# Early-fusion layer on one core: the front part reordered so that group 0 of the tokens goes first on every engine

## The diff under test

Each engine's queue is put in another order: group 0 goes through all front steps first, and steps of groups 1 to 3 stand between the first steps of the pair pipeline, ahead of pair 0's turn in the loop. The patches of groups 0 and 1 are loaded ahead of the other inputs, small vectors come in one load, and weights are laid out so that a partition's bytes lie together; the load of `Wkv` is in two halves, keys and values. The token norm is two fused operations in place of four. The copies of the transposed keys of groups 0 and 1 move from ScalarE to VectorE, the product of the mean from GpSimd to VectorE, and the last token product is in two halves. The buffer of squares is its own, where it used to share `rows_sb`.

```diff
@@ SyncE
-            for g in range(GROUPS):
-                sp.dma_start(pat[:, g, :], patches[g * P:(g + 1) * P, :]).then_inc(ld_pat[g], 16)
-                if g == 0:
-                    sp.dma_start(ln1g_sb[:], ln1_g).then_inc(ld_rows[0], 16)
-                    sp.dma_start(ln1b_sb[:], ln1_b).then_inc(ld_rows[0], 16)
-                    sp.dma_start(tokW_sb[:], tokW.rearrange("(c p) n -> p c n", p=P)).then_inc(ld_tok, 16)
...
+            load_patches(0)
+            sp.dma_start(vec_sb[:], vec).then_inc(ld_vec, 16)
+            load_patches(1)
+            sp.dma_start(nullk[:].rearrange("r a d -> r (a d)"), null_k).then_inc(ld_misc, 16)
+            sp.dma_start(nullv[QB:QB + NULL, :], null_v).then_inc(ld_misc, 16)
+            load(tokW_sb, tokW, ld_tok)
+            load_patches(2)
+            load_patches(3)
+            load(rows_sb[:], rows, ld_rows)
+            load_txt(0)
+            load(Wr_sb, Wr, ld_sel)
...
+            load_txt(1)
+            load(Wq_sb[:], Wq, ld_qk)
+            kv = Wkv.rearrange("p (c n) -> p c n", c=DC)
+            sp.dma_start(Wkv_sb[:, :, 0:INNER], kv[:, :, 0:INNER]).then_inc(ld_qk, 16)
+            load_txt(2)
+            load_txt(3)
+            sp.dma_start(Wkv_sb[:, :, INNER:2 * INNER], kv[:, :, INNER:2 * INNER]).then_inc(ld_v, 16)
@@ GpSimd
+            patch_rstd(0)
+            patch_rstd(1)
...
+            token_rstd(0)
...
             for hh in range(2):
                 pair_bias(0, 0, hh)
-            inv_norms(0)
+            block_rstd(0)
+            token_rstd(1)
...
+            block_rstd(1)
+            token_rstd(2)
...
+            block_rstd(2)
+            inv_norms(0)
+            token_rstd(3)
+            block_rstd(3)
             inv_norms(1)
@@ VectorE
             def token_norm(g):
-                x = tk[:, g, :]
                 dve.wait_ge(t_rstd, 2 * g + 2)
-                nc.vector.tensor_scalar(x, x, t_mv[:, g, 0:1], t_rs[:, g:g + 1], ALU.subtract, ALU.mult).then_inc(t_out, 1)
-                dve.wait_ge(t_out, 4 * g + 1)
-                nc.vector.tensor_tensor(x, x, rows_sb[:, 1, :], ALU.mult).then_inc(t_out, 1)
-                dve.wait_ge(t_out, 4 * g + 2)
+                dve.wait_ge(t_out, 3 * g + 1)
                 for lo, tile in ((0, 0), (NPATCH, 1)):
-                    nc.vector.tensor_tensor(hid[lo:lo + NPATCH, TPG * g + tile, :], tk[lo:lo + NPATCH, g, :],
-                                            rows_sb[lo:lo + NPATCH, 2, :], ALU.add).then_inc(t_out, 1)
+                    rows = slice(lo, lo + NPATCH)
+                    nc.vector.scalar_tensor_tensor(out=hid[rows, TPG * g + tile, :], in0=tk[rows, g, :],
+                                                   scalar=t_rs[rows, g:g + 1], in1=rows_sb[rows, 2, :],
+                                                   op0=ALU.mult, op1=ALU.add).then_inc(t_out, 1)
...
-            for g in range(GROUPS + 2):
-                if g < GROUPS:
-                    token_stats(g)
-                if 0 < g <= GROUPS:
-                    token_norm(g - 1)
-                if g > 1:
-                    block_norm(g - 2)
...
+            token_stats(0)
+            token_center(0)
+            txt_stats(0)
+            token_norm(0)
+            token_stats(1)
+            token_center(1)
+            block_mean(0)
+            txt_stats(1)
+            block_norm(0)
+            token_norm(1)
+            token_stats(2)
+            keys_T(0)
+            token_center(2)
+            block_mean(1)
+            txt_stats(2)
+            block_norm(1)
+            token_norm(2)
             qk_norms(0)
+            dve.wait_ge(g_aT, 1)
+            operand_v(0)
+            token_stats(3)
+            token_center(3)
+            block_mean(2)
+            txt_stats(3)
+            block_norm(2)
             qk_scale(0, 0)
+            keys_T(1)
+            token_norm(3)
             qk_norms(1)
-            dve.wait_ge(g_T, 4 * GROUPS)
             row_min(0, 0, 0)
             row_min(0, 1, 0)
+            block_mean(3)
+            block_norm(3)
             qk_scale(1, 1)
@@ ScalarE
+            second_norm(0)
             ac.wait_ge(c_simp, 1)
             for c in range(DC):
-                nc.scalar.copy(simW[:, c, :], bank[c][:]).then_inc(c_simW, 1)
...
+                nc.scalar.copy(simW[:, c, :], bank[4 + c][:]).then_inc(c_simW, 1)
+            queries_T(0)
+            second_norm(1)
             for k in range(2):
                 raw(0, k, 0)
             squares(0, 0)
...
+            second_norm(2)
@@ TensorE
+            patches_T(0)
+            patches_T(1)
+            pe.wait_ge(ld_tok, 16)
+            tokens(0)
+            patches_T(2)
+            tokens(1)
+            patches_T(3)
+            tokens(2)
...
+            keys_T(0, (0, 1))
+            queries_T(0, (2, 3))
+            tokens(3, 0, PC // 2)
...
             project_qk(0, 0)
...
+            tokens(3, PC // 2, PC)
+            pe.wait_ge(a_raw, 2)
+            project_qk(0, 1)
+            pe.wait_ge(ld_v, 16)
             pe.wait_ge(g_slotv, 2)
             project_v(0, 0)
...
+            keys_T(1, (4, 5))
+            pe.wait_ge(t_bias, 3)
+            queries_T(1, (3, 6))
             qk_T(0, 0)
...
             project_qk(0, 2)
+            pe.wait_ge(t_bias, GROUPS)
+            pe.wait_ge(a_V, TPG + 1)
+            keys_T(2, (7, 2))
+            pe.wait_ge(g_aT, 4)
+            queries_T(2, (7, 2))
             qk_T(1, 1)
+            pe.wait_ge(g_xT, 6)
+            keys_T(3, (7, 2))
             pe.wait_ge(a_qT, 2)
             pe.wait_ge(a_kT, 2)
             project_qk(0, 3)
+            pe.wait_ge(g_aT, 6)
+            queries_T(3, (7, 2))
```

More of the change, by code:

```diff
@@ L35, with build_program @@
 BIG = 3.0e38
-def build_program(nc, patches, txt, ln1_g, ln1_b, tokW, tok_b, ln2_g, ln2_b, norm_g, norm_b, Wq, Wkv,
-                  q_scale, k_scale, null_k, null_v, Wout, WupT, WdownT, Wr, keysT, downT, upE, out):
+VEC_AT = (0, PC, 2 * PC, 2 * PC + DC, 2 * PC + 2 * DC, 2 * PC + 2 * DC + 2)
+VECS = VEC_AT[-1]
+def build_program(nc, patches, txt, vec, tokW, rows, Wq, Wkv, null_k, null_v, Wout, WupT, WdownT, Wr, keysT,
+                  downT, upE, out):
     fp32, fp16, u32 = mybir.dt.float32, mybir.dt.float16, mybir.dt.uint32
@@ L55, in sem @@
             return ctx.enter_context(nc.semaphore(name))
-        ln1g_sb = sb("ln1g_sb", [P, PC])
-        ln1b_sb = sb("ln1b_sb", [P, PC])
+        vec_sb = sb("vec_sb", [P, VECS])
+        ln1g_sb, ln1b_sb, ng_sb, nb_sb, qk_raw = (vec_sb[:, lo:hi] for lo, hi in zip(VEC_AT, VEC_AT[1:]))
         rows_sb = sb("rows_sb", [P, 3, DIM])
-        ng_sb = sb("ng_sb", [P, DC])
-        nb_sb = sb("nb_sb", [P, DC])
         Wup_sb = sb("Wup_sb", [P, DC, FF])
@@ L241, in _, with load_txt @@
[L241 to L246, removed]
+            def load_txt(g):
+                sp.dma_start(hid[NPATCH:P, TPG * g, :], txt[2 * g, 0:NPATCH, :]).then_inc(ld_txt[g], 16)
+                sp.dma_start(hid[0:NPATCH, TPG * g + 1, :], txt[2 * g, NPATCH:TXT, :]).then_inc(ld_txt[g], 16)
+                sp.dma_start(hid[:, TPG * g + 2, :], txt[2 * g + 1, :, :]).then_inc(ld_txt[g], 16)
@@ L247, in _ @@
+            load(rows_sb[:], rows, ld_rows)
+            load_txt(0)
+            load(Wr_sb, Wr, ld_sel)
+            sp.wait_ge(c_pool, 3)
             sp.dma_start(keyB[0:RN, :, 0:NKEY], keysT[0:RN]).then_inc(ld_sel, 16)
             sp.dma_start(keyB[RN:P, :, NKEY:P], keysT[RN:P]).then_inc(ld_sel, 16)
[L249 to L252, removed]
@@ L286, in _ @@
                                     pattern=[[-1, P]], channel_multiplier=1).then_inc(c_ident, 1)
-            nc.gpsimd.affine_select(out=ident16[:], in_=ident16[:], compare_op=ALU.not_equal, fill=1.0, base=0,
-                                    pattern=[[-1, P]], channel_multiplier=1).then_inc(c_spread, 1)
+            nc.gpsimd.memset(keyB, 0.0).then_inc(c_pool, 1)
+            nc.gpsimd.memset(spread[:], 0.0).then_inc(c_pool, 1)
+            pool.wait_ge(c_pool, 4)
             nc.gpsimd.affine_select(out=spread[0:NKEY], in_=spread[0:NKEY], compare_op=ALU.not_equal, fill=-1.0,
@@ L290, in _, with rstd @@
                                     base=0, pattern=[[0, EX], [-1, NKEY]], channel_multiplier=1).then_inc(c_spread, 1)
-            pool.wait_ge(c_spread, 2)
+            def rstd(var, dst, before, done, scale=1.0, eps=EPS):
+                pool.wait_ge(*before)
+                nc.gpsimd.tensor_scalar(dst, var, scale, eps, ALU.mult, ALU.add).then_inc(done[0], 1)
+                pool.wait_ge(done[0], done[1])
+                nc.gpsimd.tensor_tensor(dst, dst, half[:, 0:dst.shape[-1]], ALU.pow).then_inc(done[0], 1)
@@ new lines, in patch_rstd, with token_rstd, block_rstd @@
+            def patch_rstd(g):
+                rstd(p_mv[:, g, 1:2], p_rs[:, g:g + 1], (p_stats, 3 * g + 3), (p_rstd, 2 * g + 1))
+            def token_rstd(g):
```

(153 more changed lines are left out.)

166 lines of the change are left out of this document (70 added, 96 removed).

## The program it belongs to

```python
x = _layernorm(x.reshape(B, -1, PH * PW * C), ln1_g, ln1_b)     # 8 images, 64 patches of 768
x = jnp.einsum('bnd,de->bne', x, W) + b                          # tokens of 256
h = _layernorm(x, ln2_g, ln2_b)
h = jnp.concatenate([h, txt], axis=1)                            # 8 x 192 tokens
a = _layernorm(h)                                                # keys and values
xn = _layernorm(a) * norm_g + norm_b                             # queries
q, (k, v) = xn @ Wq, jnp.split(a @ Wkv, 2, axis=-1)              # 16 heads of 64
q, k = _l2norm(q) * q_scale, _l2norm(k) * k_scale                # null keys and values in front of k, v
attn = softmax(causal(q @ k.T * SCALE + slopes * bias))
h = h + (attn @ v) @ Wout
h = h + dense(_layernorm(h)) + experts(_layernorm(h))            # top-8 keys, 4 heads, 1024 experts
```

## Baseline

| what | before |
|---|---|
| median of 3 runs | 632.4 us (631.97 to 632.45) |
| the profiled execution's own time | 633.0 us |
| its span in the profile | 631.2 us |
| TensorE (PE) busy | 586.9 us, 93% |
| VectorE (DVE) busy | 532.2 us, 84% |
| ScalarE (ACT) busy | 445.8 us, 71% |
| GpSimd (POOL) busy | 382.1 us, 61% |
| granted TensorE clock, mean | 0.978 |

### Its profile

The page is one execution under the profiler, slowest core; times in us unless marked ns, Lnnn a source line. Parts: engine busy times, 40 slices in busy tenths (PEclk is TensorE's granted clock), DMA queues, the critical chain, the costliest instruction groups (busy, mean ns, idle before and its releaser), DMA issues.

```text
span 631.2 us, 14453 instructions
## 1 busy us (share of the span) xinstructions
PE 586.9 (93%) x4369; PEld 483.1 (77%) x4369; DVE 532.2 (84%) x1809; ACT 445.8 (71%) x1355; POOL 382.1 (61%) x454
## 2 busy tenths in 40 slices
PE   1958899999999999999998599999999999999897
PEld 1848799988888898888875277787777777777686
DVE  4483799989998899999877989999999999999881
ACT  1477798879888888888765755855765764774850
POOL 7285577666666776666624466566567467468450
PEclk9969999999999999999998889999999999999899
DMA  8940000000000000000002100100110111000000
GB/s 245 336 172 1 1 2 3 2 3 3 1 2 2 3 1 2 2 2 4 1 2 65 36 17 18 35 29 5 33 33 0 33 52 39 0 8 10 0 9 18
DMA packets 19295, 19.37 MB, mean 31 GB/s; under 512 B 2194, under 2 KB 17698, under 8 KB 18980
## 3 DMA queue, kind: packets, MB, share of 16 engines
q1 hardware_dynamic: 19236, 18.64, 8.8%
HBM read 12.87 MB, written 1.57 MB: 23 GB/s over the span
## 4 chain that ended last, share of the span: by engine, by line
PE 79%; DVE 11%; issue 3%; ACT 2%; POOL 2%; DMA 1%; SPq 0%; DVEq 0%; ACTq 0%; POOLq 0%
PE psum L1071 13%; PE psum L1161 6%; PE psum L1142 6%; PE psum L1277 6%; PE psum L1271 6%; PE psum L1092 6%; PE psum L1081 5%; PE psum L1251 5%; PE psum L1115 5%; PE psum L1102 5%; PE psum L1265 4%; PE psum L1155 3%; PE psum L1258 3%; PE psum L1126 3%; PE psum L1034 1%
## 5 line engine op out<-in xcount | busy, mean ns | idle before, releaser
L419 POOL TENSOR_TENSOR pxy<-epx 128x1024 f32<-128x1024 f32 x48 | 90.3, 1902 | 74.4 <-ACT epx L852 74.4
L366 POOL TENSOR_TENSOR pbias<-dist,slope 96x292 f32<-96x292 f32 x64 | 70.8, 1107 | 23.4 <-POOL kT L356 10.4
L351 POOL TENSOR_TENSOR rn<-rn,half 128x12 f32<-128x12 f32 x32 | 73.4, 2295 | 2.7
L729 DVE SCALAR_TENSOR_TENSOR wh<-psum,gsil 128x1024 f32<-128x1024 f32 x48 | 58.5, 1221 | 9.9 <-PE psum L1258 8.6
L1071 PE MATMUL psum<-Wq_sb,xnT_all 128*128 128x128 f32 x384 | 62.0, 284 | 1.8 <-ACT kT L827 1.8
L819 ACT ACTIVATE up_sb<-up_sb,rowmin 96x98 f32<-96x98 f32 (+1 forms) x128 | 51.7, 406 | 14.6 <-DVE rowmin L562 14.6
L819 ACT ACTIVATE S<-S,rowmin 96x98 f32<-96x98 f32 (+1 forms) x128 | 51.7, 407 | 10.8 <-DVE rowmin L562 10.7
L1071 PE MATMUL psum<-Wkv_sb,aT_all 128*128 128x128 f32 x384 | 58.9, 276 | 0.0
L713 DVE SCALAR_TENSOR_TENSOR pxy<-psum,rz,pxy 128x1024 f32<-128x1024 f32 x48 | 58.2, 1274 | 0.0
L428 POOL TENSOR_TENSOR wh<-wh 128x1024 f32<-128x1024 f32 x22 | 52.0, 2365 | 6.8 <-DVE wh L738 6.8
L1071 PEld LDWEIGHTS psum<-Wq_sb,xnT_all 128*128 128x128 f32 x384 | 50.9, 193 | 5.7 <-ACT qT L825 2.2
(11 more groups left out here) (154 smaller groups left out, 1536.9 us busy)
## 6 DMA issues: line engine op xcount, KB each, us to landing
oTs<-oT SPq DMA_DIRECT2D x8, 512.0 KB, 3.5
Wkv_sb<-Wkv SPq DMA_DIRECT2D x1, 2048.0 KB, 9.4
oT<-patches SPq DMA_DIRECT2D x4, 384.0 KB, 7.1
out<-hid SPq DMA_DIRECT2D x12, 128.0 KB, 1.7
Wq_sb<-Wq SPq DMA_DIRECT2D x1, 1024.0 KB, 4.9
Wout_sb<-Wout SPq DMA_DIRECT2D x1, 1024.0 KB, 11.6
Wup_sb<-WupT SPq DMA_DIRECT2D x1, 1024.0 KB, 13.5
down_sb<-downT SPq DMA_DIRECT2D x1, 1024.0 KB, 11.1
```

What stands on the lines that cost most here:

```text
L351: nc.gpsimd.tensor_tensor(rn[:], rn[:], half[:, 0:4 * TPG], ALU.pow).then_inc(a_rn, 1)
L366: nc.gpsimd.tensor_tensor(pbias[:, hh, :], dist[:], slope[:, bass.ds(m * 2 + hh, 1)].broadcast_to([QB, SC]), ALU.mult).then_inc(a_bias, 1)
L419: nc.gpsimd.tensor_tensor(pxy[:, h], e[:, h * EX:(h + 1) * EX].unsqueeze(2).broadcast_to([P, EX, NKEY]), e[:, RH * EX + h * NKEY:RH * EX + ...
L729: nc.vector.scalar_tensor_tensor(out=wh[:, h, :], in0=psum[:, at * 512:at * 512 + EXPERTS], scalar=0.0, in1=gsil[:, h].rearrange("p x y -> ...
```

## On the chip

The edit saved 1.8% of the run time.

The kernel after takes 621.1 us (median of 4 runs, 619.8 to 621.8) against 632.2 us for the kernel before in the same job. The ratio is 0.9821, with a 95% interval of 0.9805 to 0.9838: 1.8% faster, which is 11.3 us of the 632.4 us of before (the two medians alone lie 11.1 us apart).

The account below looks back on a forecast made before the run. The pair loop was taken as TensorE-bound and unchanged, the front ahead of it not. From 632.4 us, 21 saved before the first projection and 5 given back behind it made 616.4; predicted 616 us, between 609 and 623.

Parts of the forecast that it names:

- What the front gives up, the whole kernel gives up: Front ahead of the pair loop: time saved there was to shorten the whole kernel equally, as the loop stays the same.
- the first rstd: Front, GpSimd: with the two patch tiles loaded first, it was to reach this step about 4 us earlier.
- the first projection at 25 us, 21 us sooner: End of the front: group 0 passes the engines alone, so TensorE's first projection starts at 25 us in place of 46.23.
- The sum: Whole kernel: 632.4 us before, less 21 at the first projection, plus 5 in the stretch behind, gives 616.4 us.
- The second term: From first projection to pair loop: work of later groups moves in, so it takes 35 us in place of 29.8.
- +6 and +7.7: Same stretch, busy time: TensorE's 25.0 us was to become about 31, ScalarE's 23.3 about 31.
- a few more waits: Same stretch: waiting added to the engines' busy time of about 31 us, for 35 us in all.
- The weights were there in time: Loads ahead of the first projection: query and key weights should just be there when needed.
- about 6 MB: Loads: the amount said to lie ahead of the query and key weights, in larger pieces.

## Looking back

### Why the prediction was right in its direction, and where it was off

**The forecast of 616 us, measured 621.1.** Direction and range (609 to 623) held. The gain was put at 16.4 us and was 11.3.

**The main cause.** The first projection starts 16.8 us sooner (46.23 to 29.48 us), and the stretch from there to the projection of pair 1 became 6.1 us longer (33.4 to 39.5 us): together 10.7 us of the 11.8 us by which the profiled span became shorter. Behind that point the kernel is the same, TensorE-bound at 8.3 us a pair. "What the front gives up, the whole kernel gives up" was right.

**The order is half of it.** The prediction credited the whole to group 0 going first, together with early patches and an early rstd. With all of the change but the order the kernel was 5.4 us faster than before; the order (with the key copies on VectorE, the split token product and the earlier steps for the null keys) brought the other 5.9 us. In the traces the order with these moves takes the first projection from 39.45 to 29.48 us, 10.0 us, and lengthens the stretch behind by 6.0. The loads alone brought nothing (ratio 0.9992), as GpSimd still came to the first rstd at 9.11 us; taken out of the finished change they cost about 4 us. In the change GpSimd came to it at 5.20 us, 3.9 us sooner and as forecast.

**The term that was mis-sized: the first projection at 25 us, 21 us sooner.** It came at 29.48 us, 16.8 us sooner, and this is 4.2 of the 5.1 us missed. Group 0 did not pass the engines alone. VectorE was to reach the token steps at about 12 us and reached them at 16.09: these 4.1 us are nearly the whole delay, as ScalarE's norms (23.05 us against 18 to 19) and its transposed copies (26.75 us against 22 to 23) were then late by no more than about 4.5. VectorE came after the statistics and norms of patches 2 and 3, and after 0.85 us of waiting for the null keys' powers on GpSimd. GpSimd then made distances and slopes before group 0's token rstd (0.70 us of waiting), and ran the first bias while VectorE's two fused steps took 1.70 us (about 1.0 us for each later group). TensorE waited 2.45 us for the normed tiles, and the half token product placed ahead of the first projection took 2.49 us at a granted clock of 0.73, where the half behind it took 1.46. That clock cost little here: in an execution in which the half took 1.46 us, the first projection came only 0.5 us sooner (28.98), as it then waited 0.90 us for VectorE's copy of the keys.

**Mending that term does not give the forecast.** With group 0's token steps ahead of the last patch norm, the null keys and GpSimd's first bias, they began at 13.48 us, the first projection came at 25.74 us, nearly where it had been forecast, and the kernel took 620.7 us, no measurable gain. The sum treated the two stretches as independent. They are not: with group 0 sooner still, the stretch behind grew from 39.5 to 41.5 us. By the chain of waits, half of these 2.0 us come from GpSimd's distances, slopes and bias, which now held group 1 in place of group 0. The other half is a lower TensorE clock: the first scores and the projection behind them took 6.70 us in place of 5.73. From there to pair 1's projection it is 21.0 us in both kernels.

**The second term: the stretch behind becomes 5 us longer.** Measured +6.1. TensorE's busy time in it rose from 28.6 to 32.9 us and ScalarE's from 26.1 to 30.8. The prediction had +6 and +7.7 on a slightly shorter stretch; both were counted too high, and "a few more waits" too low: TensorE's idle time in the stretch was to fall from 4.8 to 4 us, and rose from 4.8 to 6.6. The sum had no term for TensorE's clock either. After TensorE's wait of 2.23 us the first scores and the next projection took 1.69 + 4.04 us where they took 1.24 + 2.89 before, 1.6 us more; the first projection, which had run at the low clock before, got 0.7 us back (2.69 in place of 3.40), so that 0.9 us of the 6.1 are the clock. Of TensorE's waits there, 6.5 us, all end with a step of ScalarE, and ScalarE in its turn stood 4.3 us for VectorE's product of the mean and 3.2 us for TensorE. ScalarE's queue has no slack in the later part: with its norm of group 3 done three times, the 2.94 us added stood whole on the chain and the kernel became 7.0 us slower, of which 5.9 us show in the trace. Moving that norm to VectorE, which idled 5.0 us there, cut the gap between the third and the fourth projection by the norm's 1.5 us in the trace, but the kernel's time (ratio 0.9809, interval 0.9793 to 0.9825) can't be told from that of the change (0.9821), so that its worth in time is not shown.

**The weights were there in time**, as forecast: between 10 and 20 us the loads ran at 335 GB/s in place of 191, and no projection waited for a transfer. The "about 6 MB" ahead of them count them too: the loads issued ahead of `Wq` come to about 4 MB, and with `Wq` and the keys' half of `Wkv` it is about 6 MB.

**The fused token norm saves next to nothing.** Before, the steps of one group took 0.39 + 0.43 + 2 x 0.42 = 1.66 us; after, 0.48 + 2 x 0.57 = 1.62 us in the mean of the four groups. In group 0 two of them ran beside GpSimd's bias and took 1.70 us, in the others about 1.0. The prediction gave the fusion no term, and it was not run by itself.

**What stays open:** how the 5.4 us without the order divide over the early rstd, the early table load and the loads in company was not tried apart, nor were the split token product and the key copies by themselves. What makes TensorE's clock fall after one wait and not after another was not tried either.

### What to carry to other kernels

When the first unit of work is sent ahead through in-order queues, count two things: when it reaches the first stage that must not idle, and how much of the other units' work now stands inside the stretch behind. Here 10.0 us won by the order gave 6.0 back. And look at the engine next in line before speeding up a load: the same loads were worth nothing while GpSimd was late, and about 4 us once it was early.

### What the runs showed of the hardware

A wait of TensorE can cost more than its own length. With ScalarE's norm tripled, TensorE stood 4.46 us and then ran each four matmuls of a projection in 1.06 us in place of 0.61; the granted clock from 56 to 60 us was 0.50, which is the lower of its levels, 1.2 in place of 2.4 GHz. Timeline and stretch of that kernel:

```profile
55.38 1.19 PE L1156 MATMUL psum<-Wq_sb,xnT_all 128*128 128x128 f32 x4 [4.46 <-ACT kT L885]
56.36 1.06 PE L1156 MATMUL psum<-Wkv_sb,aT_all 128*128 128x128 f32 x4
...
64.99 0.61 PE L1156 MATMUL psum<-Wkv_sb,aT_all 128*128 128x128 f32 x4
```

```profile
52.00:56.00 4.00, 0.62 (x3) 0.66 (x4) 0.00 (x0) 4.00 (x12) 1.89 (x1) 0.79 0.00 0
56.00:60.00 4.00, 4.00 (x21) 4.00 (x21) 1.95 (x6) 2.16 (x8) 0.00 (x0) 0.50 0.00 0
```

The Trainium skill, "TensorE: Matmul & The Clock Gate", Part 1, says that the throttled state is the default and that activity releases it; these rows agree, as the clock fell during the wait and full speed came back only after a stretch of dense work. In the change itself the same happened on a small scale: around TensorE's 2.45 us of waiting, which ended at 25.16 us, the granted clock was 0.73 (24 to 28 us), and the half token product behind it took 2.49 us in place of 1.46. After its 2.23 us of waiting before 42.24 us the clock was 0.71 from 44 to 48 us, and a projection of 24 matmuls took 4.04 us. It need not happen: in the execution with the norm tripled, waits of 1.86 and 1.96 us at the same two places were followed by full speed (1.46 and 2.89 us). First the stretch of the kernel after, then the half product of that other execution:

```profile
24.00:28.00 4.00, 2.83 (x14) 2.68 (x15) 3.87 (x14) 2.83 (x6) 2.02 (x5) 0.73 1.03 429
```

```profile
26.62 1.46 PE L1106 MATMUL psum<-oT 128*128 128x256 f32 x6
```

VectorE's steps with two inputs in SBUF can take longer beside GpSimd. Timeline of the kernel after:

```profile
8.59 1.51 POOL L322 TENSOR_SCALAR_AFFINE_SELECT spread<-spread 16x1024 f16<-16x1024 f16 x1 [0.21 <-POOL oT L305]
...
9.01 1.09 DVE L552 TENSOR_TENSOR qks<-vec_sb 128x1 f32<-128x1 f32 x1
...
18.64 1.50 POOL L368 TENSOR_TENSOR pbias<-dist,slope 96x292 f32<-96x292 f32 x2
```

The product of one column took 1.09 us and ended at 10.10 us, as GpSimd's selection did; before, with GpSimd elsewhere, the same product took 0.15 us. The two fused token steps of group 0, which take 1.70 us, ran beside GpSimd's two bias products in the same way; those of groups 1 to 3 take 0.98 to 1.03 us, and with GpSimd's bias moved behind them group 0's took 0.99 us:

```profile
16.13 0.99 DVE L510 SCALAR_TENSOR_TENSOR hid<-oT,rows_sb 64x256 f32<-64x256 f32 x2
```

The Trainium skill, "SBUF — State Buffer", section "Who interferes with whom", says that a VectorE instruction with two SBUF inputs contends with a GpSimd instruction that reads SBUF; these rows agree.
